# A graph layer's edge sums: 224 instead of 208 of 782 groups ordered by source, and one-hot rows for chunks of six node blocks

### What is the reference?

```python
h = relu(layernorm(x))
edge_in  = concat(h[dst], edge_attr)                       # 400000 x 128
flow_out = segment_sum(mlp2(edge_in, Wo1, bo1, Wo2, bo2) * (src < dst), src)
flow_in  = segment_sum(mlp2(edge_in, Wi1, bi1, Wi2, bi2) * (src > dst), src)
out = x + mlp2(concat(flow_in, flow_out), Wn1, bn1, Wn2, bn2)
# mlp2(h) = relu(relu(h @ W1 + b1) @ W2 + b2), 64 or 128 -> 128 -> 64
```

### What does the change do?

16 more groups are sorted, 224 in 8 batches (six of 32, two of 16), one in 3.4 positions instead of 3.63 after the first batch. A chunk has 6 node blocks instead of 4, and so 3 pairs instead of 2. The one-hot rows of a unit are made for those node blocks alone that its tile can meet, and no longer for the whole chunk. There are 11 buffers of 768 columns instead of 16 of 512 for them. A pair is taken at most 6 units after its last one (10 before), and may be taken up to 6 units after the first unit that needs its buffer again has had its one-hot rows made, if that is at the same position. Of the pieces of the scattered tables, which are set to zero first, 3 instead of 9 are left to GpSimd ahead of the scatters, and the first phase clears two in each of its steps instead of one.

```diff
--- before.py
+++ after.py
@@ -23,12 +23,13 @@
 PICKS = 2 * 3 * WINDOW
 EPS = 1e-5
 EARLY = 21
-LATE = 9
+LATE = 3
+PER_STEP = 2
 CLEARING = 3
 TABLES = 3
 
-SPACING = (3,) + 5 * (3.63,) + (5,)
-SIZES = 6 * (32,) + (16,)
+SPACING = (3,) + 6 * (3.4,) + (3.75,)
+SIZES = 6 * (32,) + 2 * (16,)
 BATCHES = len(SPACING)
 SORTED = sum(SIZES)
 STARTS = [sum(SIZES[:b]) for b in range(BATCHES + 1)]
@@ -42,11 +43,11 @@
 VAL = ONE + 1
 ROW = VAL + 3
 SPAN = ONE + 1
-CHUNK = 4
+CHUNK = 6
 TAIL = 2e-6
-BEHIND = 10
+BEHIND = 6
 FIN = 6
-HOT = 16
+HOT = 11
 LAST = 4
 SAMES = 5
 BOTHS = 3
@@ -190,7 +191,8 @@
                     self.first_use.setdefault(FIRST_LOT[batch] + lot, len(self.units) + len(mine))
                 for b in tiles:
                     blocks = [h for h in range(h0, h1) if low[b] < (h + 1) * P and high[b] > h * P]
-                    mine.append({"chunk": chunk, "tile": b, "lot": FIRST_LOT[batch] + b // LOT, "width": (h1 - h0) * P,
+                    mine.append({"chunk": chunk, "tile": b, "lot": FIRST_LOT[batch] + b // LOT,
+                                 "from": blocks[0] - h0, "to": blocks[-1] + 1 - h0,
                                  "blocks": [(h - h0, pairs[(h - h0) // 2], (h - h0) % 2) for h in blocks]})
             for k, unit in enumerate(mine):
                 unit["position"] = begin + k * (end - begin) // len(mine)
@@ -209,7 +211,8 @@
         for q, pair in enumerate(self.pairs):
             after = min(pair["last"] + BEHIND, len(self.units) - 1)
             if q + 3 < len(self.pairs):
-                after = min(after, self.pairs[q + 3]["first"] - 1)
+                first = self.pairs[q + 3]["first"]
+                after = min(after, first + HOT - 5, self.at_position[self.units[first]["position"]][-1])
             assert after >= pair["last"]
             position = self.units[pair["last"]]["position"]
             mine = self.at_position[position]
@@ -280,7 +283,7 @@
         sums = sb("sums", [P, sh.node_blocks + out_blocks, FEAT])
         with ExitStack() as edges:
             keep["cols"] = edges.enter_context(nc.sbuf_tensor("cols", [P, sh.groups, FIELDS], I16))
-            keep["count"] = edges.enter_context(nc.sbuf_tensor("count", [P, GROUP], U16))
+            keep["count"] = edges.enter_context(nc.sbuf_tensor("count", [P, CHUNK * P], U16))
             keep["rank_row"] = edges.enter_context(nc.sbuf_tensor("rank_row", [P, GROUP], I16))
             keep["order_col"] = edges.enter_context(nc.sbuf_tensor("order_col", [P, SORTED, TILES], F32))
             keep["values"] = edges.enter_context(nc.sbuf_tensor("values", [P, SORTED, TILES, 2], BF16))
@@ -497,7 +500,8 @@
                 sp.dma_start(proj.rearrange("(p m) n -> p (m n)", p=P)[:, s * lot:(s + 1) * lot],
                              proj_parts[:, s % RING3, :, :, :].rearrange("p m k h -> p (m k h)")
                              ).then_inc(proj_stored[s % RING3], 16)
-                clear_tables(sp, keep["zeros"], pieces, tables_zeroed, EARLY + s, EARLY + s + 1)
+                clear_tables(sp, keep["zeros"], pieces, tables_zeroed, min(EARLY + PER_STEP * s, len(pieces)),
+                             min(EARLY + PER_STEP * (s + 1), len(pieces)))
                 if s == COLS_FROM + 1:
                     sp.wait_ge(order_made, SB)
                     sp.dma_start(order_keys.rearrange("(b q) e -> q b e", q=P), order_r).then_inc(order_stored, 16)
@@ -514,7 +518,7 @@
                     sp.wait_ge(rows_made, 1)
                     sp.dma_start(row_keys.rearrange("(b q) k -> q b k", q=P),
                                  rows_u.rearrange("q b k e -> q b (k e)")).then_inc(rows_stored, 16)
-            clear_tables(sp, keep["zeros"], pieces, tables_zeroed, EARLY + steps, len(pieces))
+            clear_tables(sp, keep["zeros"], pieces, tables_zeroed, EARLY + PER_STEP * steps, len(pieces))
             sp.wait_ge(key_copied, NB)
             sp.dma_start(key_cols, key_col[:].rearrange("p g t -> p (g t)")).then_inc(key_stored, 16)
             sp.wait_ge(key_stored, 16)
@@ -533,7 +537,7 @@
             pool.memset(eps[:], EPS).then_inc(const_made, 1)
             pool.iota(spare[:], pattern=[[0, 1]], base=sh.slots, channel_multiplier=1,
                       allow_small_or_imprecise_dtypes=True).then_inc(const_made, 1)
-            pool.iota(count[:], pattern=[[1, GROUP]], base=0, channel_multiplier=0,
+            pool.iota(count[:], pattern=[[1, CHUNK * P]], base=0, channel_multiplier=0,
                       allow_small_or_imprecise_dtypes=True).then_inc(const_made, 1)
             pool.iota(rank_row[:], pattern=[[-2, GROUP]], base=GROUP, channel_multiplier=0,
                       allow_small_or_imprecise_dtypes=True).then_inc(const_made, 1)
@@ -758,7 +762,7 @@
             for b in range(SB):
                 nc.vector.scalar_tensor_tensor(order_r[:, b, :].rearrange("q (t p) -> q p t", t=TILES),
                                                src_r[:, b, :].rearrange("q (p t) -> q p t", t=TILES), float(GROUP),
-                                               count[:].rearrange("q (t p) -> q p t", t=TILES),
+                                               count[:, 0:GROUP].rearrange("q (t p) -> q p t", t=TILES),
                                                ALU.mult, ALU.add).then_inc(order_made, 1)
             link(nc.vector.tensor_scalar(place[:], place[:], 0.5, None, ALU.subtract))
             rest_of(3)
@@ -1085,7 +1089,8 @@
                 if u >= HOT:
                     dve.wait_ge(multiplied, u - HOT + 1)
                 at = unit["tile"] - t0
-                nc.vector.tensor_scalar(hot[:, u % HOT, 0:unit["width"]], keep["count"][:, 0:unit["width"]],
+                needed = slice(unit["from"] * P, unit["to"] * P)
+                nc.vector.tensor_scalar(hot[:, u % HOT, needed], keep["count"][:, needed],
                                         offset[:, c % 2, at:at + 1], None, ALU.is_equal).then_inc(hot_made, 1)
 
             def mask(n):
```

### What did one profiled run look like?

How to read it: one execution, slowest core, us unless ns; L and a number is a source line. 1 busy time by engine, 2 the same in 40 slices (tenths; PEclk the granted TensorE clock), 3 DMA queues, 4 the chain that set the end, 5 groups by cost and what they waited for, 6 DMA issues and landing times. The chain is left out here.

```text
span 4800.5 us, 121104 instructions
## 1 busy us (share of the span) xinstructions
PE 4240.8 (88%) x35383; PEld 3560.2 (74%) x35383; DVE 4050.8 (84%) x16118; ACT 3008.6 (63%) x6309; POOL 3799.6 (79%) x2349
## 2 busy tenths in 40 slices
PE   5688789999999999999999999999999999999865
PEld 4466567787777777777777778887778778888753
DVE  7666578888888888988888988899888899999964
ACT  4588766666666666666666666666666665554222
POOL 5588888888888888888888888888888888888751
PEclk9899999999999999999999999999999999999987
DMA  7877676666766666766667666667666666666456
GB/s 271 224 139 135 119 134 122 116 122 113 131 115 120 118 119 115 131 121 120 116 115 129 120 117 122 114 119 131 118 120 119 116 125 110 107 111 105 63 121 199
DMA packets 951619, 609.82 MB, mean 127 GB/s; under 512 B 706960, under 2 KB 834197, under 8 KB 948636
## 3 DMA queue, kind: packets, MB, share of 16 engines
q1 hardware_dynamic: 492312, 475.77, 34.8%
q0 software_dynamic: 331296, 79.09, 28.0%
q10 hardware_dynamic: 127370, 47.16, 4.0%
HBM read 435.57 MB, written 166.11 MB: 125 GB/s over the span
## 5 line engine op out<-in xcount | busy, mean ns | idle before, releaser
L1387 POOL DMA_INDIRECT flow<-flow_sb,slot_u x2296 | 3707.5, 1615 | 808.7 <-issue 629.9
L1206 PE MATMUL ps_s<-tile_sb,hot 128*128 128x193 bf16 x14988 | 1528.1, 249 | 273.4 <-DVE hot L1088 250.6
L1206 PEld LDWEIGHTS ps_s<-tile_sb,hot 128*128 128x128 bf16 x14988 | 1276.7, 99 | 463.9 <-DVE hot L1088 419.9
L1088 DVE TENSOR_SCALAR hot<-count,offset 128x512 bf16<-128x512 uint16 (+2 forms) x4479 | 1419.3, 377 | 6.8 <-DVE offset L1082 0.2
L1253 PE MATMUL ps_z<-w_second,hidden 128*128 128x128 f32 x6256 | 854.9, 281 | 57.3 <-ACT hidden L1328 56.8
L1253 PEld LDWEIGHTS ps_z<-w_second,hidden 128*128 128x128 f32 x6256 | 779.3, 196 | 78.4 <-ACT hidden L1328 77.9
L1263 PE MATMUL ps_h<-maskedT,w_edge 128*128 128x512 f32 x1564 | 826.2, 610 | 0.0
L1298 ACT ACTIVATE maskedT<-ps_t 128x512 f32<-128x512 f32 x782 | 460.6, 589 | 537.3 <-PE ps_t L1239 527.8
L1275 PEld LDWEIGHTS ps_f<-both,same 128*128 128x128 f32 x4592 | 605.7, 192 | 209.3 <-issue 189.3
L1328 ACT ACTIVATE hidden<-ps_h 128x512 f32<-128x512 f32 x782 | 461.4, 590 | 380.1 <-PE ps_h L1266 376.8
L1134 DVE SCALAR_TENSOR_TENSOR same<-keys_sb,col,tri 128x128 f32<-128x128 uint16 x2296 | 669.2, 343 | 0.0
(11 more groups left out here) (133 smaller groups left out, 3679.9 us busy)
## 6 DMA issues: line engine op xcount, KB each, us to landing
keys_sb<-row_keys SPq DMA_DIRECT2D x574, 256.0 KB
edges_sb<-in_edge_attr SPq DMA_DIRECT2D x782, 128.0 KB
order_sb<-order_keys SPq DMA_DIRECT2D x208, 256.0 KB
stash<-in_order ACTq DMA_DIRECT2D x208, 196.0 KB
tile_sb<-stash SPq DMA_DIRECT2D x104, 392.0 KB
flow<-flow_sb,slot_u POOLq DMA_INDIRECT x2296
keys_sb<-row_keys SPq DMA_DIRECT2D x208, 128.0 KB
window<-proj SPq DMA_DIRECT2D x782, 31.5 KB
```

The costliest lines, as they stand in the source:

```text
L1088: nc.vector.tensor_scalar(hot[:, u % HOT, 0:unit["width"]], keep["count"][:, 0:unit["width"]], offset[:, c % 2, at:at + 1], None, ALU.is_e ...
L1206: last = nc.tensor.matmul(ps_s[:, q % 3, side * SPAN:(side + 1) * SPAN], hot[:, u % HOT, b * P:(b + 1) * P], tile_sb[:, unit["lot"] % FIN, ...
L1387: pool.indirect_dma_start(out=tables[c], out_offset=bass.IndirectOffsetOnAxis(ap=slot_u[:, k % FLOWS, t:t + 1], axis=0), in_=flow_sb[:, k ...
```

### How fast was the old version?

| | |
|---|---|
| median of 3 runs | 4802.49 us (4794.92 to 4816.24) |
| profiled execution, its own time / span | 4802.31 us / 4800.5 us |
| TensorE busy | 4240.8 us (88%) |
| VectorE busy | 4050.8 us (84%) |
| GpSimd busy | 3799.6 us (79%) |
| ScalarE busy | 3008.6 us (63%) |
| granted TensorE clock, mean | 0.971 |

### Did it help?

Run time went up by 0.64%.

The changed kernel took 4829.38 us (median of 8 runs, 4820.07 to 4835.62) beside 4797.48 us for the kernel before: ratio 1.0064, 95% interval 1.0052 to 1.0077. Measured again beside later runs it came to 1.0051 (1.0033 to 1.0069). The forecast was 4,725 us, within 4,655 to 4,810.

The account below looks back on a forecast made before the run. The prediction took GpSimd's scatters to set the pace, with TensorE 93% busy behind. It summed 50 us in the middle, 20 near the end and 8 at the start to about 78 us less: 4,725 us, range 4,655 to 4,810.

Parts of the forecast that it names:

- 121 us for 64 scatters: On GpSimd: 16 more sorted groups remove 64 scatters at 1.89 us each, 121 us, most of it not reached.
- 8 us for the earlier start: Ahead of the first scatter: six fewer clearings on GpSimd, about 2 us each, give perhaps 8 us.
- about 3,500 one-hot rows of 0.34 us: On VectorE: an estimated 3,500 one-hot rows for 4,479, a little wider, near 0.34 us for 0.317.
- 220 less for the rows, 50 more for the pairs: VectorE's work: about -220 us from fewer one-hot rows, +50 us for some 50 more pairs taken.
- 20 us for a less busy VectorE near the end: Between 4400 and 4600 us, VectorE is busy 191 of 200 us and GpSimd waits; less VectorE work gains 20 us.
- 98% in the long middle: TensorE's share of GpSimd's new pace with about 1,150 more sorting matmuls, 117 us; the best stretch shows 96%.
- about 70 of the 121 us would be lost there and 50 won: In the middle TensorE lacks room, so most of the 121 us is not reached; 50 us counted.
- the step spread the added matmuls evenly: TensorE step: about 1,150 added sorting matmuls at 0.102 us, 117 us, judged against the middle's pace.
- 1.89 us for each scatter: On GpSimd: busy time plus about 0.30 us of issue per scatter, used to price the 64 removed scatters.
- The feared other side: Strongest way to slower (slower: 0.11): TensorE and VectorE wait at some 400 pairs, half a microsecond each, 200 us, near 4,880 us.

### Why the forecast of 78 us less became 32 us more

**Main cause.** Sorting 16 more groups did take 124 us from GpSimd, which sets the pace, but the change gave more than that back in three places, each shown by a run that undid it. (1) TensorE had too little room for the 1,199 added matmuls: GpSimd's waits rose by 94 us, most of it in 54 positions in which the plan crowds 43 matmuls each. With 1,199 matmuls left out the kernel took 0.9956 of the time before, with all of them 1.0064 and, in a second measurement, 1.0051. (2) The wider one-hot rows made each scatter 25 ns longer, 56 us in all; with no row wider than 512 columns the changed kernel took 0.9983. (3) One load in the last phase went from 36 rows to 38 and cost 15 us by the traces; with it in two DMAs the kernel took 0.9995, by the ratios 27 us less than with one, of which 12 stay unexplained. No single one is the whole: undoing any one of them brought the time to that of the kernel before, or a little under it. All three undone with 224 sorted groups was not tried. With the old 208 groups, which have neither the added matmuls nor the longer load, and with the rest of the change, the kernel took 1.0009, and 0.9914 with no row wider than 512 columns. So the 16 more sorted groups cost 0.4 to 0.55 points in the one pair of kernels and 0.7 in the other: without them, and with narrow rows, the rest of the change is a gain of 0.9%. (The kernels with narrow rows leave out what a tile adds beyond its first four node blocks, so they show a price and are of no use as they are.)

**Two steps failed, and one cost was missed.** The prediction spread TensorE's added work evenly, and it held the price of a scatter fixed; a load that grew by two rows was not in it. Each is taken up below.

**Right: what falls away.** The prediction had 121 us for 64 scatters and 8 us for the earlier start; the trace shows 103.4 + 20.7 us and 8.3 us. It had about 3,500 one-hot rows of 0.34 us (3,534 of 0.33), and VectorE's busy time fell by 203 us (forecast: 220 less for the rows, 50 more for the pairs). Its 20 us for a less busy VectorE near the end are borne out too: with the old number of sorted groups and the rest of the change the last 23 positions took 211.0 us for 231.3.

**Right in kind, wrong in place: TensorE.** The prediction counted that TensorE would need 98% in the long middle (positions 101 to 644), could do 96%, and that about 70 of the 121 us would be lost there and 50 won. TensorE did reach 95 to 96%, but the middle won 20 us only (3036.8 for 3056.4). And the step spread the added matmuls evenly. The plan runs a batch's matmuls during the sorting of the next batch, and the one after the last batch of 32 has half as many groups at closer spacing than before: 2,336 matmuls on 54 positions instead of 78. Those 54 positions (644 to 698) took 423.9 us where the kernel before took 316.7. From 3700 to 4100 us GpSimd waited 94 us for results that pass through TensorE, which was busy for 94% of that time. The later positions gave back 56 us (698 to 758: 353.4 for 377.5; 758 to 781: 198.9 for 231.3), more than the 20 us that the prediction had there. That crowding is not a mistake of spacing alone: with the sorted groups spread more evenly the 54 positions took 328.5 us, but positions 101 to 644 took 3104.4 instead of 3036.8, and the whole came only to 1.0008. The work has to go somewhere, and every stretch is nearly full.

**Wrong: the price of a scatter.** The sum took 1.89 us for each scatter, busy time and issue, from the kernel before and held it fixed. This term was mis-sized: the busy time of a scatter rose from 1,615 to 1,640 ns, and from 1,617 to 1,648 in the long middle. The step looked at VectorE's one-hot rows only as work of VectorE. With the old number of sorted groups and chunks of six, VectorE had 324 us less of such rows to do, and the kernel took 1.0009 of the time before: what was won in the last positions was lost in the long middle (3094.1 for 3056.4), where GpSimd set the pace, and GpSimd had become slower. With these rows limited to 512 columns and all else the same it took 0.9914, and a scatter 1,617 ns in the middle: 0.95 points, about 46 us.

The Trainium skill, "SBUF — State Buffer", section "Who interferes with whom", says that VectorE and GpSimd share a pair of SBUF ports, for which an instruction of VectorE in a two-port mode, which this kind of operation can enter, contends with GpSimd: the one that issues first holds the pair for its whole length, and the other one blocks. The traces agree that GpSimd is held up beside VectorE's wide rows (median 1,639 ns); beside rows of 512 columns, of the same operation and types, they show nothing of it in the median (1,556 ns). Why the width decides was not tried; that the ports are the cause is argued, not shown.

**Missed: a load that changed shape.** With 224 sorted groups the sums by destination have two more rows of 25,088 bytes, and the last phase's first addition waits for their load. With 36 rows 12 packets were under way at a time, and all landed in 8.3 us; with 38 rows 2 at a time, and 27.8 us. The stretch from the start of the last scatter to the end went from 99.8 to 114.3 us, and to 99.0 with the load split into 32 and 6 rows. The Trainium skill, "DMA: Bandwidth & Descriptors", section "Why a DMA increments its semaphore by 16 and not by 1", gives the rule: a DMA uses the largest number of engines, up to 16, that divides the slowest dimension of both its sides. By it 36 rows get 12 and 38 rows get 2, and the packets in the trace agree.

**The feared other side did not come.** The prediction named 200 us of waits between TensorE and VectorE, as three pairs of a chunk share three PSUM buffers. TensorE's waits for pairs being taken rose from 20 to 69 us in all, with 3.5 us of them from 3700 to 4100 us, the crowded stretch, and the kernel that kept this arrangement with narrow rows and the old number of sorted groups was 0.9% faster than before.

### What carries over to other kernels?

When one engine sets the pace and two others are some 90% busy, work moved off the first may buy little, or cost time as here, unless the plan shows, stretch by stretch, where the others will take it; an average over the span hides the crowded stretch. A wider instruction on an engine with slack can lengthen the instructions of the engine that has none: read the mean of the pace-setter's instruction after the change, not only its count. And when a size changes, look at every DMA whose number of rows follows from it.

### What did the runs show of the hardware?

In the long middle GpSimd's indirect DMA took 1,556 ns (median) where VectorE's uint16 to bf16 compares of 512 columns ran beside it for 60% of its time, and 1,639 ns beside the same of 768 columns; over the runs 1,555 to 1,556 ns beside the narrow ones and 1,632 to 1,640 ns beside the wide ones. A load of 38 rows took 27.8 us, and one of 36 rows, with 5% fewer bytes, 8.3 us.
